# LayerNorm products and a small copy moved from VectorE to ScalarE in a recurrent attention kernel

### What is the reference?

```python
xn = (x - mean(x)) / sqrt(var(x) + eps)                    # per token
q, k, v = xn @ Wq.T, xn @ Wk.T, xn @ Wv.T                  # 8 heads of 128
g = sigmoid(xn @ Wg.T + bg)
q, k = rms_norm(q) * qk_gain, rms_norm(k)
y_in = softmax(mask(q @ k.T / sqrt(128))) @ v              # in each chunk of 64
state = state * prod(g) + k.T @ v                          # from chunk to chunk
y = (y_in + q @ state) @ Wo.T
ffn = sigmoid(xr @ W_r.T) * (relu(xk @ W_k.T) ** 2 @ W_v.T)  # xr, xk mix xn with the token before
out = x + y * silu(ffn)
```

### What was edited?

The four `xn` products of a sequence are made by ScalarE as scale times x plus shift, after its v copies in tile 0. VectorE makes the 128x4 `shift` (minus mean times rstd) for them in tile 0 after the `att` product. The copy of the transposed rms factors goes from VectorE, between `top` and the subtraction, to ScalarE: ahead of the v copies in tiles 0 and 1, between the two p copies in tiles 2 and 3. In tile 1 the first copy of v stands ahead of exp, as it already did in tiles 0 and 3.

```diff
-        V_BEFORE_EXP = (0, 3)
+        V_BEFORE_EXP = (0, 1, 3)
...
+            def xn_stage(s, par):
+                act.wait_ge(shift_ready, s + 1)
+                for j in range(NT):
+                    last = act.activation(xn[par][:, j, :], xs[par][:, j, :], ACT.Identity, bias=shift[:, j:j + 1],
+                                          scale=rstd[:, j:j + 1])
+                last.then_inc(xn_ready, 1)
+
+            def factorsT_stage(b, count):
+                act.wait_ge(factorsT_filled, count)
+                act.activation(factorsT[b][:, :], BK[1][0:NR, 0:P], ACT.Copy).then_inc(factorsT_ready, 1)
...
                     if makes_p:
-                        for i in range(2):
-                            p_stage(s + 1, 1 - par, p_heads(j, i), job(s, j, p_at(i)))
+                        p_stage(s + 1, 1 - par, p_heads(j, 0), job(s, j, p_at(0)))
+                    if nxt:
+                        factorsT_stage(nb, g + 2)
+                    if makes_p:
+                        p_stage(s + 1, 1 - par, p_heads(j, 1), job(s, j, p_at(1)))
...
+                    if j == 0 and not last_s:
+                        xn_stage(s + 1, 1 - par)
...
-            def norm_stage(s, par):
+            def shift_stage(s):
                 dve.wait_ge(var_ready, s + 1)
                 dve.wait_ge(rstd_ready, s + 1)
-                for j in range(NT):
-                    last = dve.tensor_scalar(xn[par][:, j, :], xs[par][:, j, :], mean_var[:, j, 0:1],
-                                             rstd[:, j:j + 1], ALU.subtract, ALU.mult)
-                last.then_inc(xn_ready, 1)
+                dve.scalar_tensor_tensor(shift[:, :], mean_var[:, :, 0], -1.0, rstd[:, :], ALU.mult, ALU.mult)\
+                    .then_inc(shift_ready, 1)
...
                     if j == 1:
-                        if not last_s:
-                            norm_stage(s + 1, 1 - par)
                         r_stage(s, 1)
...
-                    if nxt:
-                        factorsT_stage((j + 1) % 2, g + 2)
...
                     dve.tensor_tensor(att[b][CH:P, :, 0:CH], SCh[CH:P, :, 0:CH], kr[CH:P, :, 0:CH], ALU.mult)
+                    if j == 0 and not last_s:
+                        shift_stage(s + 1)
```

More of the change, by code:

```diff
@@ L92, in build @@
         rstd = sb("rstd", [P, NT])
+        shift = sb("shift", [P, NT])
         xn = pair("xn", [P, NT, D])
@@ L170, in build @@
         rstd_ready = sem("rstd_ready")
+        shift_ready = sem("shift_ready")
         xn_ready = sem("xn_ready")
@@ L692, in _ @@
             norm_stage(0)
+            xn_stage(0, 0)
             xT_stage(0, 0)
@@ L713, in _ @@
                 v_stage(0, H + 4, i, 0)
+            factorsT_stage(0, 1)
             def attT_stage(b, g):
@@ L869, in setup_stage @@
                 last.then_inc(setup_read, 1)
-            def factorsT_stage(b, count):
-                dve.wait_ge(factorsT_filled, count)
-                dve.tensor_copy(factorsT[b][:, :], BK[1][0:NR, 0:P]).then_inc(factorsT_ready, 1)
             def state_update(s, j, half):
@@ L886, in _ @@
             norm_stats(0, 0, 16)
-            norm_stage(0, 0)
+            shift_stage(0)
             dve.memset(span[:, :, :], 0.0).then_inc(zeroed, 1)
@@ L912, in _ @@
             setup_stage(10)
-            factorsT_stage(0, 1)
             def run(s, par, last_s):
```

### What did one profiled run look like?

One profiled execution on the slowest core, in us unless ns is written; L12 is line 12 of the kernel. 1 busy time (PEld: TensorE's weight loads), 2 busy tenths in 40 slices (PEclk: granted clock), 3 DMA queues, 4 the chain that ended last, 5 costly groups with the idle time before them and its releaser, 6 DMA issues.

```text
span 1045.3 us, 17878 instructions
## 1 busy us (share of the span) xinstructions
PE 965.9 (92%) x5820; PEld 787.3 (75%) x5820; DVE 892.7 (85%) x1448; ACT 710.8 (68%) x2969; POOL 595.7 (57%) x511
## 2 busy tenths in 40 slices
PE   5889999898999989999898999989999898999995
PEld 4678777786877878777786877878777786877885
DVE  4399888989888898988989988898988989988895
ACT  4666677676775766677676776766677576776761
POOL 1265665655566465665655566475664656566482
PEclk9899999999999999999999999999999999999997
DMA  4122222122132132222123132122223123122121
GB/s 108 42 102 80 74 82 101 52 82 102 52 112 81 45 110 82 71 83 102 51 83 111 42 113 82 51 103 82 71 82 103 51 82 112 42 103 82 56 87 51
DMA packets 40988, 83.67 MB, mean 80 GB/s; under 512 B 3512, under 2 KB 32576, under 8 KB 32704
## 3 DMA queue, kind: packets, MB, share of 16 engines
q1 hardware_dynamic: 40896, 82.53, 22.3%
HBM read 77.80 MB, written 4.72 MB: 79 GB/s over the span
## 4 chain that ended last, share of the span: by engine, by line
PE 61%; DVE 27%; issue 4%; ACT 4%; POOL 2%; DMA 1%; SPq 1%; POOLq 0%; ACTq 0%; DVEq 0%
PE PJ L409 26%; PE OUT L451 9%; PE SC L554 8%; DVE xn L800 6%; PE OUT L459 5%; PE SC L439 4%; DVE r_sig L835 3%; ACT vp L688 3%; POOL att L1103 2%; DVE total L977 2%; DVE p_q L926 2%; PE BK L431 1%; DVE own L956 1%; PE MI L394 1%; PE MI L380 1%
## 5 line engine op out<-in xcount | busy, mean ns | idle before, releaser
L674 ACT ACTIVATE wqk_in<-PJ 128x128 f32<-128x128 f32 x1024 | 272.5, 298 | 14.5 <-PE PJ L409 11.0
L674 ACT ACTIVATION_READ_ACCUMULATOR wqk_in<-PJ 128x1 f32 x1024 | 232.6, 230 | 0.0
L1103 POOL TENSOR_TENSOR att<-own,inv_total 64x512 f32<-64x512 f32 x64 | 94.8, 1481 | 183.8 <-DVE inv_total L979 183.7
L409 PE MATMUL PJ<-w_hi,xT_hi 128*128 128x512 f32 x384 | 184.1, 479 | 13.0 <-ACT vp L688 11.7
L1070 POOL TENSOR_TENSOR wo_in<-p_q,q_decay 128x512 f32<-128x512 f32 x96 | 126.2, 1333 | 64.9 <-DVE p_q L926 64.9
L926 DVE TENSOR_TENSOR p_q<-p_raw,factors 128x512 f32<-128x512 f32 x128 | 95.9, 789 | 70.0 <-DMA factors<-factors_hbm 68.2
L409 PE MATMUL PJ<-w_hi,xT_lo 128*128 128x512 f32 x384 | 151.6, 395 | 0.0
L409 PE MATMUL PJ<-w_lo,xT_hi 128*128 128x512 f32 x384 | 150.7, 392 | 0.0
L1081 POOL TENSOR_TENSOR v_lo<-wv_in,v_hi 128x512 fp32r<-128x512 f32 x96 | 124.5, 1317 | 23.1 <-ACT v_hi L627 23.1
L554 PEld LDWEIGHTS SC<-xT,p_q 128*128 128x128 f32 x1024 | 125.8, 194 | 9.3 <-DVE p_q L926 3.1
L451 PEld LDWEIGHTS OUT<-attT,vp 128*128 128x128 f32 x1024 | 127.1, 196 | 6.2 <-issue 0.8
(11 more groups left out here) (145 smaller groups left out, 2009.6 us busy)
## 6 DMA issues: line engine op xcount, KB each, us to landing
factors<-factors_hbm SPq DMA_DIRECT2D x64, 1024.0 KB, 4.6
xs<-in_x SPq DMA_DIRECT2D x16, 256.0 KB, 5.1
y<-in_x SPq DMA_DIRECT2D x16, 256.0 KB, 2.7
out<-y SPq DMA_DIRECT2D x16, 256.0 KB, 2.4
factors_hbm<-factorsT SPq DMA_DIRECT2D x64, 8.0 KB, 1.3
wqk_in<-in_Wq SPq DMA_DIRECT2D x1, 512.0 KB, 4.5
wqk_in<-in_Wk SPq DMA_DIRECT2D x1, 512.0 KB, 5.7
wo_in<-in_Wo SPq DMA_DIRECT2D x1, 512.0 KB, 5.0
```

The lines of the kernel that those rows point to most:

```text
L409: last = pe.matmul(pb[:, :], lhsT, rhs, start=(i == 0), stop=(i == len(hi_lo_pairs) - 1))
L674: last = act.activation(squared[:, k * HB + i, :], PJ[k % 2][:, i * D:(i + 1) * D], ACT.Square, accum_out=ssq[b][:, k * HB + i:k * HB + i ...
L1103: pool.tensor_tensor(att[b][CH:P, :, CH:P], own[b][CH:P, :, :], inv_total[b][CH:P, :].rearrange("p (h o) -> p h o", o=1) .broadcast_to([CH ...
```

### How long did it take before?

| what | before |
|---|---|
| median time | 1045.46 us |
| time of the profiled execution | 1047.06 us |
| span of the profiled execution | 1045.3 us |
| TensorE (PE) busy | 965.9 us (92%) |
| VectorE (DVE) busy | 892.7 us (85%) |
| ScalarE (ACT) busy | 710.8 us (68%) |
| GpSimd (POOL) busy | 595.7 us (57%) |
| share of the last chain: PE, DVE, ACT | 61%, 27%, 4% |
| of it line 800 on VectorE (`xn`) | 6% |
| granted TensorE clock | 0.991 of full speed |

### What did the forecast say?

TensorE bounds every stage but tile 1, where VectorE does; 3.23 us less 0.4 and 0.2 gives 2.6 to 3.1 us in 15 sequences, plus 3 us in tile 2: 46 us off, 999.5 us, between 990 and 1014.

### Faster or slower?

The kernel now needs 3.7% less time.

The changed kernel takes 1006.16 us (median of four runs, 1006.0 to 1008.14) against 1045.55 us of the kernel before in the same comparison: a ratio of 0.9625, 95% interval 0.9604 to 0.9646, or 39.4 us less. The span of the profiled execution fell from 1045.3 to 1004.2 us.

What follows compares the result with a forecast made beforehand.

Steps and rivals of the forecast that it cites:

- tile 1 was the only stage not bound by TensorE: Tile 1 of each sequence: VectorE sets the pace there, reaching the scores about 3.4 us late; elsewhere TensorE is nearly full.
- TensorE's four waits: Tile 1, on VectorE's chain: xn 1.14 us, copied factors 0.72, v 0.79, attention weights 0.58; 3.23 us a sequence.
- The price on ScalarE: Ahead of tile 1's first squares: four products take 0.8 to 1.2 us, delaying TensorE's third product about 0.4 us.
- The wait left at the turn: End of tile 1: exp now follows v's copy, so some 0.2 us of wait stays before the turn.
- The 3 us in tile 2: Tile 2: taking the 0.28 us copy off VectorE ahead of exp may give 0.2 us a sequence, 3 us.
- The sum: Tile 1's 2.6 to 3.1 us in 15 sequences, 39 to 47 us, with tile 2's 3 us: 46 us off.
- The two losses: Tile 1: 0.4 us delay from the products on ScalarE and 0.2 us wait before the turn, per sequence.
- The way it could have ended slower: ScalarE's products cost 1.1 us each, projections wait some 4 us a sequence for PJ banks; about 1060 us; slower 0.03.

### Why was the prediction right, and where its sum was off?

The main cause of the gain is that the four LayerNorm products left the place ahead of tile 1's softmax on VectorE, where they took 4.44 us. With this part alone the kernel took 1002.26 us against 1047.45 us before in the same comparison (ratio 0.9568, 95% interval 0.9541 to 0.9595), better than the 1006.16 us of the whole change; with everything but this part it took 1057.53 us, 0.9% slower than before, with the stage of tile 1 only 0.17 us shorter (the loss came with a lowered TensorE clock in the stage behind).

**That tile 1 was the only stage not bound by TensorE: right.** From one turn (TensorE's transposes of the attention weights) to the next tile 1 fell from 17.71 to 15.22 us, and the other three stages did not move by more than 0.01 us. The 2.49 us, 15 times, are 37.4 of the 39.4 us.

**That TensorE's four waits (3.23 us of idle time for xn, the copied rms factors, v and the attention weights) were one delay: right.** With the products alone moved, and the copy and the order of exp as before, the waits for the factors and for v's first copy went too. With the copy and the order alone, the waits only moved: 3.34 us were left.

**The price on ScalarE: a mis-sized term.** The prediction took 0.8 to 1.2 us for the four products, by the columns of a longer one (512 columns, 0.79 us), and counted 0.4 us of it as a new wait. They took 1.54 us, 0.48 us each and 0.385 us from one to the next. TensorE was idle for 0.70 us and started its next product 0.95 us later than before; with the products further back on ScalarE the stage was 0.97 us shorter (14.25 us, 996.12 us in all), so 0.97 us is their price. The error was to scale by columns: with a quarter of the columns a product still took 0.48 us against 0.79 us. The Trainium skill, in "ScalarE: Activation LUTs" (What ACT_TABLE_LOAD costs), gives 186 ns and 0.833 ns a column, 93 ns more for each pointer operand, and 93 ns of overlap. Two pointers and 128 columns come to 479 ns by it, and 386 ns apart, an estimate from that page; the trace has 483 ns (median) and 385 ns.

**The wait left at the turn: forecast as 0.2 us, measured as 0.45 us of idle time, and what made it was misjudged.** The prediction counted v's copy ahead of exp among what wins. Once VectorE is early, v's copy is what exp waits for. With only this order undone the stage was 14.60 us and the kernel took 998.3 us: the order cost 0.62 us a sequence.

**The 3 us in tile 2, from the 0.28 us copy taken off VectorE: wrong.** Tile 2 takes 17.38 us in both kernels. VectorE's subtraction ahead of exp begins 0.4 us earlier behind the turn, and takes 0.4 us longer. In the changed kernel VectorE's timeline has

```profile
560.94 1.46 DVE L979 TENSOR_TENSOR own<-own,top 128x512 f32<-128x512 f32 x1
```

and GpSimd's has, in the same stretch,

```profile
560.81 2.49 POOL L1104 TENSOR_TENSOR woT<-woT,decay 128x512 f32<-128x512 f32 x2 [2.34 <-PE OUT L461]
```

The same subtraction took 0.69 us in the median, and 1.06 us in this tile before. Exp began 12.32 us behind the turn in both kernels (523.44 less 511.12 us before, 562.43 less 550.11 us after). That GpSimd's product held the subtraction is borne out by one sequence of the kernel with exp first in tile 1. There the subtraction began 0.05 us ahead of that product:

```profile
497.76 0.69 DVE L979 TENSOR_TENSOR own<-own,top 128x512 f32<-128x512 f32 x1
497.81 2.55 POOL L1104 TENSOR_TENSOR woT<-woT,decay 128x512 f32<-128x512 f32 x2 [2.52 <-PE OUT L461]
```

It took 0.69 us, exp began 11.35 us behind the turn, and the stage took 16.93 us, where 17.35 us is that kernel's median. So there was a gain to be had in tile 2, and the change came too late for it by the 0.13 us by which GpSimd was first. No run was made to test this.

**The sum: near in part by luck.** Forecast were 3.23 us less 0.4 and less 0.2, 2.6 to 3.1 us a sequence, and 3 us of tile 2, 46 us in all. It was 2.49 us a sequence, nothing in tile 2, and some 2 us at the kernel's ends that the trace does not put down to the change. The two losses were not 0.6 us but 0.97 and 0.62 us, 1.59 us. What hid most of this error is a second one: the four waits were worth more than their 3.23 us of idle time. 2.49 and 1.59 us make 4.08 us, an estimate that takes the two losses as adding up. Rows of the wait for the copied factors show why; before the change,

```profile
568.61 0.40 PE L409 MATMUL PJ<-w_hi,xT_lo 128*128 128x512 f32 x1
569.72 0.50 PE L473 MATMUL BK<-v_hi,xn_hi 128*128 128x512 f32 x1 [0.72 <-DVE factorsT L873]
```

and after it,

```profile
607.28 0.39 PE L411 MATMUL PJ<-w_hi,xT_lo 128*128 128x512 f32 x1
607.51 0.39 PE L475 MATMUL BK<-v_hi,xn_hi 128*128 128x512 f32 x1
```

From start to start it is 1.11 us before and 0.23 us after, 0.88 us, where the brackets say 0.72 us: a matmul that need not wait starts before the one ahead of it ends. Counted from start to start, the four waits come to 3.9 us in this sequence. So the sum gave the waits some 0.85 us too little (13 us in 15 sequences) and the losses some 1 us too little (15 us), and the two nearly cancelled. The direction, the stage and the cause were right by the mechanism; that the time came within 7 us was not.

**The way it could have ended slower** (ScalarE's products at 1.1 us each, the projections stalled some 4 us) came in part: the projections did stall, for 0.70 us.

### What carries over to other kernels?

Several waits of the bottleneck engine that look unrelated may be one delay: follow each back, and move the instruction that all of them share before touching the others. Price an instruction by its fixed cost as well as by its columns, and put it on its new engine where nothing stands behind it that the bottleneck engine needs. When a delay ahead of a chain goes, look again at every order that was chosen under it: here v's copy ahead of exp, harmless while exp was late, cost 0.62 us a sequence. Read the worth of a wait from start to start of the matmuls around it, and not from its idle time alone.

### What did the runs show of the hardware that was not expected?

The same VectorE product of 128x128 fp32 values by two columns took 343 ns in a stretch with GpSimd nearly idle and 1083 ns (median) in one where GpSimd worked without a pause; place and GpSimd's work changed together, so which of the two did it is argued only. Left on VectorE at the quiet place the products gave 997.0 us, against 1006.16 and 996.12 us at the two places tried on ScalarE.

A 128x512 subtraction on VectorE took 1.46 us where it began 0.13 us behind a GpSimd product and 0.69 us where it began 0.05 us ahead of one (a single case), and 0.69 us in the median.

Changing the places of TensorE's waits without shortening their sum (3.23 to 3.34 us) cost 13 us in the profiled run. With the copy and the order of exp and v changed and the products left in place, TensorE was busy for 2.0 of the 4 us ahead of tile 2's turn in all 15 sequences. In 8 of them the granted clock averaged 0.57 to 0.62 over the next 4 us, and the stage took some 1.66 us more; in the other 7 it stayed at 1.00. In the kernel before TensorE was busy for 2.6 of the same 4 us, and tile 2's stage never rose above 17.4 us.
